# Attention scores in fp32 on 32-row groups instead of stacked bf16 splits

**Profiler page.** One profiled execution on the slowest core, in us unless ns is written; L12 is line 12 of the kernel. 1 busy time (PEld: TensorE's weight loads), 2 busy tenths in 40 slices (PEclk: granted clock), 3 DMA queues, 4 the chain that ended last, 5 costly groups with the idle time before them and its releaser, 6 DMA issues. The chain is left out here.

```text
span 1688.4 us, 22070 instructions
## 1 busy us (share of the span) xinstructions
PE 1105.1 (65%) x6496; PEld 772.2 (46%) x6496; DVE 894.7 (53%) x3414; ACT 840.8 (50%) x2110; POOL 171.3 (10%) x256
## 2 busy tenths in 40 slices
PE   1477586765688586673777869566477766767465
PEld 0255364443456355452454637434354644644243
DVE  2254554665663473673674455556467346258355
ACT  1436454554553563562663655544375365356353
POOL 3001000020120100011011100001002010000101
PEclk9979797886878778796787879777588787978777
DMA  4614101012402401102321510100241240010100
GB/s 162 205 75 147 55 1 49 27 32 86 130 23 94 132 1 38 38 1 66 118 66 48 156 43 9 40 29 17 76 145 34 84 129 13 36 40 1 36 6 4
DMA packets 104079, 105.13 MB, mean 62 GB/s; under 512 B 5272, under 2 KB 99728, under 8 KB 100112
## 3 DMA queue, kind: packets, MB, share of 16 engines
q1 hardware_dynamic: 103952, 103.61, 19.0%
HBM read 67.92 MB, written 35.66 MB: 61 GB/s over the span
## 5 line engine op out<-in xcount | busy, mean ns | idle before, releaser
L644 ACT ACTIVATE p_s<-sc_s,nmax 128x256 f32<-128x256 f32 (+1 forms) x768 | 326.4, 482 | 266.2 <-DVE nmax L1089 263.7
L1089 DVE CUSTOM_DVE_ANT_0 sc_s<-bank,mbias,nsc 128x256 f32<-128x256 f32 x512 | 223.5, 479 | 249.5 <-PE bank L819 241.6
L834 PE MATMUL bank<-idt,p_s 128*128 128x128 f32 x1408 | 283.9, 332 | 71.5 <-DVE nmax L1089 50.0
L819 PE MATMUL bank<-k_stack,q_stack 72*128 72x256 bf16 (+1 forms) x768 | 175.9, 326 | 196.8 <-issue 95.1
L834 PEld LDWEIGHTS bank<-idt,p_s 128*128 128x128 f32 x1408 | 200.9, 171 | 134.9 <-issue 87.5
L819 PEld LDWEIGHTS bank<-k_stack,q_stack 72*128 72x128 bf16 x768 | 84.2, 119 | 242.4 <-issue 207.9
L1233 DVE TENSOR_TENSOR hid<-hid,bank 128x1024 f32<-128x1024 f32 x64 | 78.1, 1221 | 165.4 <-PE bank L903 120.3
L1089 DVE CUSTOM_DVE_ANT_0 sc_s<-bank,rel 128x128 f32<-128x128 f32 (+1 forms) x256 | 80.5, 354 | 125.1 <-POOL rel L535 63.2
L911 PE MATMUL bank<-xT,w_s 128*128 128x256 f32 x512 | 141.1, 425 | 0.1
L636 ACT ACTIVATE pT<-bank 128x512 f32<-128x512 f32 (+1 forms) x192 | 107.5, 560 | 51.0 <-PE bank L834 48.8
L919 PE MATMUL bank<-hid,w_s 128*128 128x256 f32 x512 | 128.9, 397 | 6.0 <-DVE hid L1233 6.0
(11 more groups left out here) (153 smaller groups left out, 1521.8 us busy)
## 6 DMA issues: line engine op xcount, KB each, us to landing
g_dram<-g_out SPq DMA_DIRECT2D x64, 256.0 KB, 2.6
rel<-g_dram SPq DMA_DIRECT2D x32, 512.0 KB, 4.0
q_stack<-q_dram SPq DMA_DIRECT2D x24, 576.0 KB
k_stack<-k_dram SPq DMA_DIRECT2D x72, 192.0 KB
g_dram<-g_out SPq DMA_DIRECT2D x64, 128.0 KB, 2.2
rel<-g_dram SPq DMA_DIRECT2D x32, 256.0 KB, 2.8
q_dram<-q_parts SPq DMA_DIRECT2D x24, 192.0 KB, 2.1
k_dram<-k_parts SPq DMA_DIRECT2D x24, 192.0 KB, 2.6
```

The lines of the kernel that those rows point to most:

```text
L644: t.done(act.activation(p_s[:, m % 3, lo:hi], sc_s[:, m % 3, lo:hi], ACT.Exp, bias=nmax[:, u, half:half + 1], scale=-1.0), exped)
L819: ins = pe.matmul(bank_[:, lo:hi], q_stack[:, b, u, P * half:P * (half + 1)], k_stack[:, b, u, 0:hi - lo], start=True, stop=True)
L834: ins = pe.transpose(bank_[:, to:to + P], p_s[:, e % 3, lo:lo + P], idt[:, :])
L1089: ins = v.tensor_tensor_reduce(sc_s[:, m % 3, lo:hi], score_bank(m)[:, lo:hi], add, scale, BIG, ALU.add, ALU.min, nmax[:, u, half:half + 1])
```

**Old kernel.**

- median of 3 runs: 1687.01 us (1684.62 to 1691.28)
- profiled execution, first to last instruction (span): 1688.4 us
- busy: TensorE (PE) / its weight loads (PEld): 1105.1 us / 772.2 us
- busy: VectorE (DVE) / ScalarE (ACT) / GpSimd (POOL): 894.7 / 840.8 / 171.3 us
- mean granted TensorE clock: 0.803 of full speed
- DMA: 105.13 MB, mean 62 GB/s

**Task.**

```
# L0                                         # L1, self and cross
q = einsum(x, Wq) + bq   # heads of 8        q = q_in @ Wq + bq
k = einsum(ctx, Wk) + bk                     k = k_in @ Wk + bk
QEr  = einsum('bhsd,ld->bhsl', q, Er)        scores = einsum('bhqd,bhkd->bhqk', q, k) / sqrt(8)
Srel = skew(QEr)                             scores = where(mask == 0, -1e9, scores)
QK   = einsum('bhsd,bhtd->bhst', q, k)       attn = softmax(scores)
attn = softmax(causal((QK + Srel) / sqrt(8)))
```

**Modification.** The split step, the three bf16 parts, the DRAM buffers and the stacks are gone. VectorE adds the bias of q straight from PSUM and writes `q_heads`: four copies of q, each multiplied by a column of zeros and ones so that in each 32-row group only the 8 rows of one head are not zero. ScalarE writes k once in fp32. The weights' columns are put in another order on the host, so that group h % 4 of copy h // 4 holds head h. Scores and relative products become fp32 matmuls of 32 rows each, and `er` comes in fp32, repeated for all heads. The v products now go to the other half of the q bank, and k has a bank of its own. The split steps are taken out of the merged lists.

```diff
-    return [("turn", b, None), ("qkv", b, a), ("split", b, a)]
+    return [("turn", b, None), ("qkv", b, a)]
...
-        q_parts, k_parts = sb("q_parts", [P, PARTS, TOK], BF16), sb("k_parts", [P, PARTS, TOK], BF16)
-        q_stack, k_stack = (sb(n, [STACK, PAIR, HEADS, SEQ], BF16) for n in ("q_stack", "k_stack"))
-        er_s, er_parts = kf[0:DH, 0:SEQ], k_parts[0:DH, :, 0:SEQ]
+        q_heads = sb("q_heads", [P, PAIR, QUADS, SEQ])
...
-            def stacks(run, b, a):
-                save_parts(run, b, q_split, q_parts, q_dram, q_saved)
-                if a == 0:
-                    stack_q(run, b)
-                save_parts(run, b, k_split, k_parts, k_dram, k_saved)
-                if a:
-                    stack_q(run, b)
-                stack_k(run, b)
...
-            def split_k(run, b):
-                g.wait_ge(k_full, 2 * (run + 1))
-                f, parts = cols_of(kf, b), k_parts[:, :, SEQ * b:SEQ * (b + 1)]
-                t.done(g.tensor_tensor(f, f, parts[:, 0, :], ALU.subtract), pool_)
-                t.settle(pool_)
-                t.done(g.tensor_copy(parts[:, 1, :], f), pool_)
-                t.settle(pool_)
-                t.done(g.tensor_tensor(parts[:, 2, :], f, parts[:, 1, :], ALU.subtract), k_split)
...
-            def project(run, b, a):
-
-                act.wait_ge(qk_proj, run + 1)
-                for n, (full, parts, c, ready, saved) in enumerate((
-                        (qf, q_parts, COL_BQ, q_full, q_saved), (kf, k_parts, COL_BK, k_full, k_saved))):
-                    if run:
-                        act.wait_ge(saved, 16 * run)
-                    for dst in (cols_of(full, b), parts[:, 0, SEQ * b:SEQ * (b + 1)]):
-                        t.done(act.activation(dst, R[0][:, SEQ * n:SEQ * (n + 1)], ACT.Identity,
-                                              bias=col[:, c + a:c + a + 1]), ready)
+            def keys(run, b, a):
+
+                act.wait_ge(k_proj, run + 1)
+                t.done(act.activation(cols_of(kf, b), R[1][:, 0:SEQ], ACT.Identity,
+                                      bias=col[:, COL_BK + a:COL_BK + a + 1]), k_ready)
...
-                for i in tiles(b):
-                    at = P * (i % HALVES)
-                    ins = pe.matmul(R[1][:, at:at + P], src[:, P * i:P * i + P], wa_s[:, W_V[a], :], start=True, stop=True)
-                ins.then_inc(v_proj, 1)
-                read_by(R[1], v_ready, run + 1)
+                pe.matmul(R[1][:, 0:SEQ], wa_s[:, W_K[a], :], cols_of(src, b), start=True, stop=True).then_inc(k_proj, 1)
+                read_by(R[1], k_ready, run + 1)
                 free(R[0])
                 pe.matmul(R[0][:, 0:SEQ], wa_s[:, W_Q[a], :], cols_of(xT, b), start=True, stop=True)
-                pe.matmul(R[0][:, SEQ:TOK], wa_s[:, W_K[a], :], cols_of(src, b), start=True, stop=True).then_inc(qk_proj, 1)
-                read_by(R[0], k_full, 2 * (run + 1))
+                for i in tiles(b):
+                    at = SEQ + P * (i % HALVES)
+                    ins = pe.matmul(R[0][:, at:at + P], src[:, P * i:P * i + P], wa_s[:, W_V[a], :], start=True, stop=True)
+                ins.then_inc(qv_proj, 1)
+                read_by(R[0], v_ready, run + 1)
+
+            def head_rows(h):
+
+                return slice(ROWS * (h % QUAD), ROWS * (h % QUAD) + ROWS)
...
-                pe.wait_ge(q_stacked[projection], 16)
+                pe.wait_ge(q_ready, projection + 1)
                 free(M)
+                at = head_rows(h)
                 for half, (lo, hi) in enumerate(((128, 256), (0, 256))):
                     c0, c1 = score_cols(0, half)
-                    ins = pe.matmul(M[:, c0:c1], q_stack[:, b, h, P * half:P * (half + 1)], er_stack[:, lo:hi],
+                    ins = pe.matmul(M[:, c0:c1], q_heads[at, b, h // QUAD, P * half:P * (half + 1)], er_s[at, lo:hi],
                                     start=True, stop=True)
...
-                    pe.wait_ge(q_stacked[projection], 16)
-                    pe.wait_ge(k_stacked[projection], 16 * PARTS)
+                    pe.wait_ge(q_ready, projection + 1)
+                    pe.wait_ge(k_ready, projection + 1)
                     pe.wait_ge(v_ready, projection + 1)
...
-                        ins = pe.matmul(bank_[:, lo:hi], q_stack[:, b, u, P * half:P * (half + 1)],
-                                        k_stack[:, b, u, 0:hi - lo], start=True, stop=True)
+                        ins = pe.matmul(bank_[:, lo:hi], q_heads[at, b, u // QUAD, P * half:P * (half + 1)],
+                                        kf[at, SEQ * b:SEQ * b + hi - lo], start=True, stop=True)
...
-            def split_q(run, b):
-                v.wait_ge(q_full, 2 * (run + 1))
-                f, parts = cols_of(qf, b), q_parts[:, :, SEQ * b:SEQ * (b + 1)]
-                serial(v.tensor_tensor(f, f, parts[:, 0, :], ALU.subtract))
-                serial(v.tensor_copy(parts[:, 1, :], f))
-                t.done(v.tensor_tensor(parts[:, 2, :], f, parts[:, 1, :], ALU.subtract), q_split)
+            def queries(run, b, a):
+
+                v.wait_ge(qv_proj, run + 1)
+                q = R[0][:, 0:SEQ].unsqueeze(1).to_broadcast([P, QUADS, SEQ])
+                own = col[:, COL_GROUP:COL_GROUP + QUADS].unsqueeze(2).to_broadcast([P, QUADS, SEQ])
+                t.done(v.scalar_tensor_tensor(q_heads[:, b], q, col[:, COL_BQ + a:COL_BQ + a + 1], own,
+                                              ALU.add, ALU.mult), q_ready)
...
                     if kind == "qkv":
+                        queries(n, b, arg)
                         values(n, b, arg)
-                    if kind == "split":
-                        split_q(n, b)
```

More of the change, by code:

```diff
@@ L54 @@
 HEADS, DH = 16, 8
-PARTS = 3
-STACK = PARTS * PARTS * DH
+ROWS = 32
 SCALE = DH ** -0.5
@@ L75 @@
 COL_BQ, COL_BK, COL_B1, COL_FB1, COL_FB2 = 0, 3, 6, 6 + CH0, 6 + CH0 + CHF
-NCOL = COL_FB2 + 1
+COL_GROUP = COL_FB2 + 1
+NCOL = COL_GROUP + HEADS * DH // ROWS
 ROW_BV, ROW_BO, ROW_G, ROW_B, ROW_R = 0, 3, 5, 8, 11
@@ L207 @@
 TURNS = [
[6 rows of a table removed]
-FIRST_TURNS = [
[4 rows of a table removed]
[6 rows of a table added]
+]
+FIRST_TURNS = [
[4 rows of a table added]
+]
 FIRST = number(merge(FIRST_TURNS, early(0) + late(0), early(1)))
@@ L250, in build @@
         idt = sb("idt", [P, P])
-        er_stack = sb("er_stack", [STACK, SEQ], BF16)
+        er_s = sb("er_s", [P, SEQ])
         pick0 = sb("pick0", [80, NEXP, P], BF16)
@@ L291, in build @@
         ga, gb, gc, gd = (sb(n, [P, TILES, 4]) for n in ("ga", "gb", "gc", "gd"))
-        combT, comb_r = qf[0:NEXP, :], kf[0:NEXP, :]
+        combT, comb_r = qf[0:NEXP, :], sb("comb_r", [NEXP, TOK])
         comb_b = sb("comb_b", [NEXP, TOK], BF16)
@@ L299, in build @@
         H, Y, M = bank[4:6], bank[6], bank[7]
-        q_dram, k_dram = (dram(n, (RUNS, PARTS, P, SEQ), BF16) for n in ("q_dram", "k_dram"))
-        er_dram = dram("er_parts_dram", (PARTS, DH, SEQ), BF16)
         g0_dram = dram("g0_dram", (PAIR * HEADS, P, P), F32)
@@ L309, in build @@
         const = sem("const")
-        er_in = sem("er_in")
-        er_split, er_saved, er_loaded = sem("er_split"), sem("er_saved"), sem("er_loaded")
         o_clear = sem("o_clear")
@@ L325, in build @@
         x1_ready = sem("x1_ready")
[L327 to L332, removed]
+        k_proj, qv_proj = sem("k_proj"), sem("qv_proj")
+        q_ready, k_ready, v_ready = sem("q_ready"), sem("k_ready"), sem("v_ready")
         qk, scored, exped, ptT = sem("qk"), sem("scored"), sem("exped"), sem("ptT")
@@ L350, in build @@
         pass_sems = range(arrive.num, sigmoid.num + 1)
-        PARAM_LOADS, WEIGHT_LOADS = 6, 4
+        PARAM_LOADS, WEIGHT_LOADS = 7, 4
         FILLS, CONSTS = 4, 12
@@ L389, in _ @@
         def _(sp):
-            sp.dma_start(er_s, er).then_inc(er_in, 16)
             for dst, src in ((idt[:, :], ident), (wa_s[:, :, :], wa), (col[:, :], cols),
-                             (row[:, :, :], rows), (wr_s[:, :, :], wr), (b2_s[:, :], b2)):
+                             (row[:, :, :], rows), (wr_s[:, :, :], wr), (b2_s[:, :], b2), (er_s[:, :], er)):
                 sp.dma_start(dst, src).then_inc(params, 16)
[L395 to L420, removed]
-            def stacks(run, b, a):
-                save_parts(run, b, q_split, q_parts, q_dram, q_saved)
-                if a == 0:
-                    stack_q(run, b)
-                save_parts(run, b, k_split, k_parts, k_dram, k_saved)
-                if a:
-                    stack_q(run, b)
-                stack_k(run, b)
             def save_g(w):
@@ L466, in walk @@
                             sp.dma_start(mbias[:, m, 2 * b:2 * b + 2, :].bitcast(I32), m_v[m][now, :, b]).then_inc(m_in[b], 16)
-                        if steps is FIRST and b == 0:
-                            stack_er()
                     if steps is FIRST and b == 0:
@@ L471, in walk @@
                             sp.dma_start(dst, src).then_inc(weights, 16)
```

(46 more changed lines are left out.)

**Outcome.** New time over old: 1.134, so slower.

The changed kernel takes 1.134 times as long as before (95% interval 1.125 to 1.143), 1913 us for 1687. Its five runs lie between 1900.52 and 1970.47 us, median 1939.37; the ratio is taken from the two of them that count as undisturbed, so 1913 us is 1.134 times 1687 and not the median. The profiled execution spans 1898.5 us.

A forecast was written before the change was run, and what follows sets the result against it. TensorE, working in order, was taken to stand still for the stacks at 24 places: 231 less 48 us, 183 removed, less 90 for fp32, 93 off 1687, a little more without pauses: 1585 us, range 1500 to 1660.

The forecast's parts named there:

- near 120 us at the clock granted: Scores and relative products on TensorE: fp32 adds 0.45 ns for each of 229,376 columns, 103 us at full clock, near 120 us.
- Removing the stacks saves 183 us net: Where projections turn into attention, 24 places: TensorE waits of 231 us go, less 48 us for a VectorE pass.
- a new VectorE pass: In place of the stack transfers: one pass over 128x1024 elements, estimated 2 us with handover, 24 times, 48 us.
- "issue" waits: Before the first scores: nine TensorE waits, 95.1 us, taken as the k_stack transfer wait under another name.
- fp32 costs 90 us: Scores and relative products on TensorE: 75 per cent of 120 us counted, the rest hidden where VectorE sets the pace.
- 75 per cent: Share of the added 120 us of fp32 TensorE time counted as showing, since VectorE sets the pace elsewhere: 90 us.
- The height of 32 rows counts for nothing: Score and relative matmuls on TensorE: priced by columns alone, with no term for 32-row height in the sum.
- the way to the other side: 384 score pairs drain the array around 32-row groups, 0.3 us a pair more, 115 us: 1739 us; slower had chance 0.09.
- A little more is saved because TensorE no longer pauses: Gaps of 10 us no longer interrupt TensorE: a little more than the 93 us saved, forecast 1585 us.
- no such overlap: Row groups of successive heads on TensorE: full-height transposes lie between them, so no gain was counted.

**Why the prediction was wrong.**

The forecast was 1585 us; the change made the kernel slower, 1913 us. The step that failed is the price of the matmuls that come in: the sum took them by columns, at the clock granted before the change ("near 120 us at the clock granted"), and put their height of 32 rows at nothing. The cause: score matmuls that are both fp32 and 32 rows high fill most of TensorE's time in the attentions, and there the chip granted half the clock (1.2 of 2.4 GHz) for most of the time. With the same fp32 matmuls at full height (scores then summed over four heads) the kernel took 1540 us, at a clock of 0.96 in the stretches with scores instead of 0.66.

- **Removing the stacks saves 183 us net: right, and more than that.** Forecast from 231 us in which TensorE stood still before first scores and first relative products, less 48 us for a new VectorE pass. With only the stacks and splits gone (scores in bf16 at full height) the kernel took 1440 us, 247 us off. Taking the "issue" waits for waits on the same transfers was sound: they went with them. The pass over q took 1284 ns, as its size had said.

- **fp32 costs 90 us: near by luck, from a wrong unit price.** The prediction took eight records in 1.83 us for eight matmuls and so 0.89 ns a column. They were four: each fp32 matmul is two records. That could be seen on the page before, where the experts' up projection (L911) counts 512 records for four matmuls in each of 64 steps. (The prediction's step from 103 us at full clock to "near 120" was small too: over the mean clock of 0.803 it is 128.) So an fp32 column costs four times a bf16 column, not twice: the pair takes 0.87 us to the start of the transposes in fp32 and 0.22 us in bf16, both at full height and full clock. The Trainium skill says the same (FP8 and Floating Point Precision, section TensorE Precision Notes: true fp32 takes four passes through the array). By columns that is 229,376 times 1.35 ns, 310 us; over the whole kernel only 102 us were seen (1440 to 1540 us, both at full height). TensorE's busy time rose by 207 us there, its idle time fell by 112 us (the wait for VectorE's maxima in front of the transposes alone from 60.2 us with bf16 to 12.8 us with fp32), and the mean clock rose from 0.858 to 0.927. So a price too low and a share in the open too high, 75 per cent, nearly cancelled.

```profile
L911 PE MATMUL bank<-xT,w_s 128*128 128x256 f32 x512 | 141.1, 425 | 0.1
```

```profile
PE bank L774 <- DVE nmax L1026: 60.2, 107, 2.5
```

```profile
PE bank L773 <- DVE nmax L1025: 12.8, 20, 1.8
```

- **The height of 32 rows counts for nothing: this step failed, by 371 us.** The prediction priced the matmuls by columns alone and named a drain around them only as the way to the other side. The drain is real, 94 us: a small 32-row matmul ahead of every pair made a kernel at full height slower by that much than the same small matmul at 128 rows (1700 to 1606 us). The Trainium skill has it (TensorEngine Tiling (Array Packing), section Key Properties: changing the tiling mode drains TensorE), and the trace agrees with 0.24 us a pair. In the kernel with the change a pair with its transposes took 0.34 us longer than at full height, both at full clock (1.64 for 1.30 us), which would be 130 us for 384 pairs, an estimate. The prediction's way to the slower side, 115 us for this, was near it, but it had nothing for the clock and its 1739 us stayed 174 us short.

- **A little more is saved because TensorE no longer pauses, and the clock stays as it was: wrong sign, and the larger part.** The sum gave 9 us for the pauses and had no term for a falling clock. The pauses went, TensorE was busy 87% of the span, and the mean clock fell from 0.803 to 0.723. In the kernel with the change, from 440 to 460 us, TensorE's records fill all 20 us at a clock of 0.50; with the same matmuls at full height they fill 20 us from 720 to 740 at 1.00. At the lower level the full-height transposes slow too: a pair with its transposes takes 3.05 us instead of 1.64. Less the drain, 277 us of the 371 are left for it. A count agrees: of the 384 score pairs 215 lie wholly at half clock, and with the same matmuls at full height 14; 215 times 1.41 us is 303 us, an estimate.

What the clock follows is narrowed by three runs. Not going to 32 rows and back as such: with a small 32-row matmul ahead of each of 384 pairs it stayed at 0.929. 32 rows in bf16 lowered it, but less: 0.805, for 0.858 in bf16 at full height, and 72 us more. Not fp32 as such: 0.927 at full height. It fell far in the one kernel that streams fp32 matmuls 32 rows high all through its attentions. How the chip weighs them isn't shown. The kernels at full height sum the scores of four heads and so compute on other numbers; whether that bears on the clock was not tried. And the 277 us were not measured alone: they are the difference of two measured prices, and the drain may cost more at half clock than the 94 us measured at full clock.

**What to carry to other kernels.**

A matmul that uses a quarter of the array's rows isn't priced by its columns alone: look at the granted clock of the stretch it will fill, and add the price of changing height on both sides. Busy TensorE records in the profile are no promise of the full clock. Count matmuls in the code against records on the page before taking a price per column from the trace; a wait that stands on the path, as the stacks did here, can be worth all that the profile says and still be lost to what replaces it.

**What the runs showed of the hardware that was not expected.**

Matmuls in different 32-row groups ran side by side where the order put a relative product (L741) next to a score pair (L758) of another group. Timeline of the kernel after, at half clock; by the order of steps these are head 4 (first group) and head 14 (third group):

```profile
450.36 0.58 PE L741 MATMUL bank<-er_s,q_heads 32*128 32x128 f32 x1
450.37 0.79 PE L758 MATMUL bank<-kf,q_heads 32*128 32x256 f32 x1
450.73 0.84 PE L741 MATMUL bank<-er_s,q_heads 32*128 32x128 f32 x2
450.96 0.63 PE L758 MATMUL bank<-kf,q_heads 32*128 32x256 f32 x1
451.37 0.63 PE L741 MATMUL bank<-er_s,q_heads 32*128 32x256 f32 x1
451.39 1.05 PE L758 MATMUL bank<-kf,q_heads 32*128 32x256 f32 x2
452.37 1.11 PE L773 MATMUL bank<-idt,p_s 128*128 128x128 f32 x4
```

Eight records of the two lines took 2.01 us to the transposes; four records of L758 alone took 2.01 us (739.44 to 741.45). The relative products beside them added no time here. The prediction had counted on no such overlap, since it expected transposes between all pairs. The Trainium skill names this gain (TensorE: Matmul & The Clock Gate, section Why this matters for your kernels: small-K matmuls in distinct row groups run concurrently) and says there too that one 32-row matmul takes the time of a 128-row one. That holds here at equal clock but for the drain, 1.64 to 1.30 us with the transposes; over the whole kernel it doesn't hold, 1913 to 1540 us, since the clock isn't equal.
